# Edge sums of a graph convolution: one span of 128 nodes per step, or two spans of 64 in column halves of TensorE

## The diff under test

A step keeps its 1024 edges but has two spans (`NWIN = 2`) of 64 nodes (`WIN`), one for each half of four tiles (`WB`). A tile is compared with 64 nodes, so `inwin` is half as wide. The products of the two halves alternate: first half into PSUM partitions 0 to 63 with the left 64 columns of the array, second half into partitions 64 to 127 with the right 64 columns. All eight are issued in one place, after the units of point 2; before, four of them came after point 0. `add_window` makes two additions of 64 nodes, one behind the other, each at a place read at run time. The semaphores `s_am` and `s_agg` count two for a step.

```diff
--- before.py
+++ after.py
@@ -324,6 +324,9 @@
 
 
 NB = 3
+NWIN = 2
+WIN = P // NWIN
+WB = B // NWIN
 POINTS = 4
 MIXW = 4 + 3 * P // 32
 MLPW = 7
@@ -499,13 +502,13 @@
         ps_x = [ctx.enter_context(nc.psum_tensor(f"ps_x{x}", [P, G * P], F32)) for x in range(2)]
 
         we = sb("we", [2 * ED, D])
-        base = sb("base", [P, S1])
-        basei = sb("basei", [1, S1], I32)
+        base = sb("base", [P, S1 * NWIN])
+        basei = sb("basei", [1, S1 * NWIN], I32)
         rel = sb("rel", [W1E, S1 * B])
         far = sb("far", [P, 2])
         io = sb("io", [P, P])
         eaT = sb("eaT", [2 * ED, 2, 2, HB // 2, W1E])
-        inwin = sb("inwin", [W1E, 2, B, P])
+        inwin = sb("inwin", [W1E, 2, B, WIN])
         nsum = sb("nsum", [P, 2, D])
         iofi, first = nsum[:, 0, 0:P].bitcast(I32), nsum[0:W1E, 1, 0:P]
         xg = sb("xg", [W1E, NB, B, D])
@@ -738,7 +741,7 @@
                 def gather(k):
 
                     if k >= NB:
-                        pool.wait_ge(s_am, k - NB + 1)
+                        pool.wait_ge(s_am, NWIN * (k - NB + 1))
                         pool.sem_inc(s_pass, 1)
                     for b in range(B):
                         pool.indirect_dma_start(xg[:, k % NB, b, :], None, M["xb_dram"],
@@ -772,17 +775,19 @@
                             if j == HB // 2 - 1:
                                 t.then_inc(s_e, 1)
 
-                def add_up(k, x):
-
-                    if x == 0:
-                        pe.wait_ge(s_win, k + 1)
-                        if k >= 2:
-                            pe.wait_ge(s_agg, k - 1)
-                    pe.wait_ge(s_msg, 2 * k + x + 1)
-                    for b in range(x * HB, x * HB + HB):
-                        t = pe.matmul(ps_a[:, k % 2, 0:D], inwin[:, k % 2, b, :], xg[:, k % NB, b, :], start=(b == 0), stop=(b == B - 1), skip_group_check=True)
-                    if x == 1:
-                        t.then_inc(s_am, 1)
+                def add_up(k):
+
+                    pe.wait_ge(s_win, k + 1)
+                    if k >= 2:
+                        pe.wait_ge(s_agg, NWIN * (k - 1))
+                    pe.wait_ge(s_msg, 2 * k + 2)
+                    for j in range(WB):
+                        for w in range(NWIN):
+                            b = w * WB + j
+                            t = pe.matmul(ps_a[w * WIN:(w + 1) * WIN, k % 2, 0:D], inwin[:, k % 2, b, :], xg[:, k % NB, b, :], start=(j == 0), stop=(j == WB - 1),
+                                          tile_position=(0, w * WIN), skip_group_check=True)
+                            if j == WB - 1:
+                                t.then_inc(s_am, 1)
 
                 def turn_sums(k):
 
@@ -920,7 +925,7 @@
                         unit(u)
 
                 pe.wait_ge(s_pre, 1)
-                pe.matmul(ps_a[:, 0, 0:S1], first[:, :], M["dst1"][:, :].rearrange("e (s b) -> e s b", b=B)[:, :, 0], start=True, stop=True).then_inc(s_base, 1)
+                pe.matmul(ps_a[:, 0, 0:S1 * NWIN], first[:, :], M["dst1"][:, :].rearrange("e (m b) -> e m b", b=WB)[:, :, 0], start=True, stop=True).then_inc(s_base, 1)
                 pe.wait_ge(s_w, 32)
                 for x in range(2):
                     project(0, x)
@@ -928,14 +933,13 @@
                     if k + 1 < S1:
                         project(k + 1, 0)
                     units(k, 0)
-                    add_up(k, 0)
                     if k:
                         turn_sums(k - 1)
                     units(k, 1)
                     if k + 1 < S1:
                         project(k + 1, 1)
                     units(k, 2)
-                    add_up(k, 1)
+                    add_up(k)
                     units(k, 3)
                 turn_sums(S1 - 1)
 
@@ -943,7 +947,7 @@
             def _(act):
                 def save_sums(k):
 
-                    act.wait_ge(s_am, k + 1)
+                    act.wait_ge(s_am, NWIN * (k + 1))
                     nc.scalar.activation(nsum[:, k % 2, :], ps_a[:, k % 2, 0:D], ACT.Copy).then_inc(s_ns, 1)
 
                 def rise(k, x):
@@ -1064,28 +1068,28 @@
                 nc.vector.memset(kmax[:, :, :], -3e38).then_inc(s_blocks, 1)
                 BLOCKS = 5 + P // HD
                 dve.wait_ge(s_base, 1)
-                c.done(nc.vector.tensor_copy(base[:, :], ps_a[:, 0, 0:S1]))
+                c.done(nc.vector.tensor_copy(base[:, :], ps_a[:, 0, 0:S1 * NWIN]))
                 dve.wait_ge(s_const, 2)
                 c.done(nc.vector.tensor_copy(io[:, :], iofi[:, :]))
                 c.last()
-                c.done(nc.vector.tensor_scalar(basei[:, :], base[0:1, :], 0.0, float(N - 1), ALU.max, ALU.min))
-                c.done(nc.vector.tensor_tensor(rel[:, :].rearrange("e (s b) -> e s b", b=B), M["dst1"][:, :].rearrange("e (s b) -> e s b", b=B),
-                                               base[0:W1E, :, None].broadcast_to([W1E, S1, B]), ALU.subtract))
+                c.done(nc.vector.tensor_scalar(basei[:, :], base[0:1, :], 0.0, float(N), ALU.max, ALU.min))
+                c.done(nc.vector.tensor_tensor(rel[:, :].rearrange("e (m b) -> e m b", b=WB), M["dst1"][:, :].rearrange("e (m b) -> e m b", b=WB),
+                                               base[0:W1E, :, None].broadcast_to([W1E, S1 * NWIN, WB]), ALU.subtract))
                 c.last()
 
                 def compare(k):
 
                     if k >= 2:
-                        dve.wait_ge(s_am, k - 1)
-                    nc.vector.tensor_tensor(inwin[:, k % 2, :, :], io[0:W1E, None, :].broadcast_to([W1E, B, P]),
-                                            rel[:, k * B:(k + 1) * B][:, :, None].broadcast_to([W1E, B, P]), ALU.is_equal).then_inc(s_win, 1)
+                        dve.wait_ge(s_am, NWIN * (k - 1))
+                    nc.vector.tensor_tensor(inwin[:, k % 2, :, :], io[0:W1E, None, 0:WIN].broadcast_to([W1E, B, WIN]),
+                                            rel[:, k * B:(k + 1) * B][:, :, None].broadcast_to([W1E, B, WIN]), ALU.is_equal).then_inc(s_win, 1)
 
                 def outside():
 
                     near = M["near"][:, :]
                     c.done(nc.vector.tensor_scalar(near, rel[:, :], 0.0, None, ALU.is_ge))
                     c.last()
-                    c.done(nc.vector.scalar_tensor_tensor(near, rel[:, :], float(P), near, ALU.is_lt, ALU.mult))
+                    c.done(nc.vector.scalar_tensor_tensor(near, rel[:, :], float(WIN), near, ALU.is_lt, ALU.mult))
                     c.last()
                     c.done(nc.vector.scalar_tensor_tensor(near, M["dst1"][:, :], float(N), near, ALU.is_ge, ALU.max))
                     c.last()
@@ -1102,12 +1106,15 @@
                 def add_window(k):
 
                     dve.wait_ge(s_nt, k + 1)
-                    if k:
-                        dve.wait_ge(s_agg, k)
-                    at = nc.values_load(basei[0:1, k:k + 1], engines=[dve.engine], min_val=0, max_val=N - 1,
-                                        skip_runtime_bounds_check_because="VectorE clamped it to these bounds")
-                    here = M["zT"][:, :, bass.ds(at, P)]
-                    nc.vector.tensor_tensor(here, ps_a[:, k % 2, D:2 * D].rearrange("p (c n) -> p c n", c=KD), here, ALU.add).then_inc(s_agg, 1)
+                    sums = ps_a[:, k % 2, D:2 * D].rearrange("p (c n) -> p c n", c=KD)
+                    for w in range(NWIN):
+                        n = k * NWIN + w
+                        if n:
+                            dve.wait_ge(s_agg, n)
+                        at = nc.values_load(basei[0:1, n:n + 1], engines=[dve.engine], min_val=0, max_val=N,
+                                            skip_runtime_bounds_check_because="VectorE clamped it to these bounds")
+                        here = M["zT"][:, :, bass.ds(at, WIN)]
+                        nc.vector.tensor_tensor(here, sums[:, :, w * WIN:(w + 1) * WIN], here, ALU.add).then_inc(s_agg, 1)
 
                 def keys(part):
 
@@ -1333,7 +1340,7 @@
                         add_window(k - 1)
                     units(k, 3)
                 add_window(S1 - 1)
-                dve.wait_ge(s_agg, S1)
+                dve.wait_ge(s_agg, NWIN * S1)
                 dve.wait_ge(s_most, 1)
                 nc.vector.tensor_copy(M["rest"][:, :], far[:, 1:2]).then_inc(s_rest, 1)
                 dve.wait_ge(s_rest, 1)
```

## The program it belongs to

```python
# dst is sorted; src, dst: 100000 indices below 6250
msg  = relu(x[src] + edge_attr @ We + be)          # (100000, 256)
aggr = segment_sum(msg, dst, num_segments=6250)    # (6250, 256)
z    = x + aggr
h    = relu(z @ W1 + b1) @ W2 + b2
...                                                # norm, mixer, attention, experts
```

## Baseline

| what | value |
|---|---|
| median of three runs | 2954.41 us |
| the profiled execution's own time | 2958.44 us |
| its span | 2956.7 us |
| TensorE busy over the span | 2220.6 us, 75% |
| GpSimd busy | 1730.4 us, 59% |
| VectorE busy | 1543.3 us, 52% |
| ScalarE busy | 764.0 us, 26% |
| first and last product of `add_up` (L783) | 116.8 us and 1487.3 us |

### Its profile

The page is one execution under the profiler, slowest core; times in us unless marked ns, Lnnn a source line. Parts: engine busy times, 40 slices in busy tenths (PEclk is TensorE's granted clock), DMA queues, the critical chain, the costliest instruction groups (busy, mean ns, idle before and its releaser), DMA issues. The chain is left out here.

```text
span 2956.7 us, 32307 instructions
## 1 busy us (share of the span) xinstructions
PE 2220.6 (75%) x10560; PEld 1599.5 (54%) x10560; DVE 1543.3 (52%) x2958; ACT 764.0 (26%) x1254; POOL 1730.4 (59%) x1689
## 2 busy tenths in 40 slices
PE   2578888899999899999979679999999990000018
PEld 2355677666766666666647546666666660000006
DVE  7778566556556655565547634433333340003984
ACT  1223343233333233332324411111111110000015
POOL 2444566456656556665525367777777777775411
PEclk9688999999999999999989789999999995555559
DMA  6744456543434343433333242222222221112627
GB/s 206 246 141 123 128 149 198 196 115 115 127 116 121 114 117 113 120 113 91 96 108 113 67 102 59 54 53 53 53 52 53 53 60 17 16 17 53 217 69 321
DMA packets 273390, 320.67 MB, mean 108 GB/s; under 512 B 98529, under 2 KB 228022, under 8 KB 272216
## 3 DMA queue, kind: packets, MB, share of 16 engines
q0 software_dynamic: 68416, 133.35, 18.4%
q1 hardware_dynamic: 160280, 144.68, 16.0%
q10 hardware_dynamic: 44544, 40.69, 4.4%
HBM read 241.24 MB, written 77.32 MB: 108 GB/s over the span
## 5 line engine op out<-in xcount | busy, mean ns | idle before, releaser
L744 POOL DMA_INDIRECT c_xg<-xb_dram,src x784 | 805.9, 1028 | 560.8 <-PE ps_a L783 329.6
L2160 POOL DMA_INDIRECT er<-row_dram,gi x784 | 741.1, 945 | 240.5 <-issue 219.8
L2556 PE MATMUL ps_c<-eo,shift 128*128 128x256 f32 x294 | 68.6, 391 | 442.6 <-ACT shift L2520 438.3
L783 PE MATMUL ps_a<-c_xg,c_inwin 128*128 128x256 f32 x1568 | 391.6, 395 | 2.5 <-ACT c_xg L952 2.5
L2215 PE MATMUL ps_em<-zT_all,ew 128*128 128x512 f32 (+1 forms) x832 | 352.8, 577 | 23.8 <-DMA eb_r<-in_eb 23.5
L2234 PE MATMUL ps_en<-ew,hid 128*128 128x256 f32 x1568 | 347.0, 379 | 0.6 <-DVE deg L2350 0.6
L783 PEld LDWEIGHTS ps_a<-c_xg,c_inwin 128*128 128x128 f32 x1568 | 300.0, 197 | 81.7 <-issue 42.4
L2234 PEld LDWEIGHTS ps_en<-ew,hid 128*128 128x128 f32 x1568 | 297.9, 190 | 60.7 <-issue 23.2
L771 PE MATMUL ps_e<-c_we,c_eaT 64*128 64x256 f32 x1568 | 236.5, 422 | 115.7 <-DVE c_xg L1100 110.8
L2556 PEld LDWEIGHTS ps_c<-eo,shift 128*128 128x128 f32 x294 | 56.3, 195 | 454.6 <-issue 447.1
L2280 ACT ACTIVATE hid<-ps_em,eb 128x512 f32<-128x512 f32 (+1 forms) x208 | 137.4, 662 | 569.8 <-PE ps_em L2215 569.5
(11 more groups left out here) (292 smaller groups left out, 2801.7 us busy)
## 6 DMA issues: line engine op xcount, KB each, us to landing
c_eaT<-in_eaT SPq DMA_DIRECT2D x196, 128.0 KB
eo_dram<-eo ACTq DMA_DIRECT2D x48, 512.0 KB, 3.0
eo<-eo_dram SPq DMA_DIRECT2D x8, 2048.0 KB, 11.3
c_xg<-xb_dram,src POOLq DMA_INDIRECT x784
er<-row_dram,gi POOLq DMA_INDIRECT x784
c_xl<-xn_dram SPq DMA_DIRECT2D x24, 512.0 KB, 4.8
c_xm<-xm_dram SPq DMA_DIRECT2D x24, 512.0 KB, 4.4
erow<-c_none ACTq DMA_DIRECT2D x1, 10240.0 KB, 45.3
```

Source lines behind the costliest of these rows:

```text
L744: pool.indirect_dma_start(xg[:, k % NB, b, :], None, M["xb_dram"], bass.IndirectOffsetOnAxis(ap=M["src1"][:, k * B + b:k * B + b + 1], axi ...
L783: t = pe.matmul(ps_a[:, k % 2, 0:D], inwin[:, k % 2, b, :], xg[:, k % NB, b, :], start=(b == 0), stop=(b == B - 1), skip_group_check=True)
L2160: pool.indirect_dma_start(er[:, r, b, :], None, M["row_dram"], bass.IndirectOffsetOnAxis(ap=gi[:, r, b:b + 1], axis=0)).then_inc(s_get[r], 16)
```

## On the chip

Faster: a run takes 2.8% less time than it did.

The changed kernel takes 2869.97 us, the median of four runs (2864.73 to 2872.45), against 2954.41 us before: a ratio of 0.9719, with a 95% interval of 0.9703 to 0.9735. That is 84 us less, with some 5 us of uncertainty. I had forecast 2828 us in a range of 2770 to 2915 us.

A forecast was written before the change was run, and what follows sets the result against it. TensorE was taken to bound the convolution; overlapping column halves would save 1.8 us a step (176 us), of which about 1.3 us a step, 127 us, would reach the end: 2828 us predicted, range 2770 to 2915 us.

The forecast's parts named there:

- That column halves overlap as row halves do: Edge-sum products on TensorE: a step's eight go from about 3.9 to about 2.1 us, 176 us over 98 steps.
- That GpSimd would not take the lead: Gathers follow TensorE: eight take about 10.5 us of a 14.0 us step, leaving GpSimd some 3.5 us on average.
- That the narrower compare and the second addition about cancel: VectorE gains about 0.5 us a step by the compare, gives most back with the second addition and its run-time address.
- That 1.3 of the 1.8 us a step reach the end, 127 us: Saving left of the products' 1.8 us a step after other limits: about 1.3 us, 127 us, giving 2827 us.
- the growing wait for VectorE that the sum had named: TensorE's 110.8 us wait for VectorE's additions ahead of the projections should grow; no size given for the growth.
- The strongest way to the other side: No overlap; late burst and two chained additions delay gather-buffer release some 0.4 us a step: about 2994 us; slower: 0.08.

## Looking back

### Why the prediction was right in direction and mechanism, and where its sum fell short

**The main cause.** Products of the two column halves run in the array at the same time. TensorE is the engine that sets the pace of the edge convolution, and the products kept it busy for 192.5 us instead of 391.6 us. With spans, additions and placement of the change but full-width products that can't overlap, the kernel took 2994.4 us; with the halves it takes 2870.0 us. Of these 124 us the narrower compare accounts for some 16 us (with the compare left wide the kernel took 2885.0 us), and the halves for the rest. With the halves in use but one half's products listed behind the other's, so that only half of the overlap was left, the kernel took 2931.4 us.

**That column halves overlap as row halves do.** Right. It was inferred from the projections, which alternate between row halves and ran eight records in 1.13 us. The forecast was 3.9 to 2.1 us a step, 176 us in all. The sum over the stage is 361 to 185 us, so 176 us. Both ends were put 0.2 us a step too high (3.7 and 1.9 us were measured), and the errors cancel in the difference. Some 14 of the 176 us are clock rather than overlap.

**That GpSimd would not take the lead.** Right. With half of the gathers left out the changed kernel took 2872.1 us, no less than with all.

**That the narrower compare and the second addition about cancel.** Right within the scatter: some 16 us gained by the one (above), and 13 to 20 us lost by the other (one addition instead of two gives 2853.0 us; two spans at full width take 2994.4 us, one span with the same placement 2979.4 us).

**That 1.3 of the 1.8 us a step reach the end, 127 us.** This is the term that was mis-sized: it measured 84 / 98 = 0.86 us. The 1.3 us was a guess, not worked out from rows. In the two profiled executions 176 us less of products made the stage 90 us shorter. The other 86 us went two ways.

- TensorE's idle time rose from 129 to 182 us. 35 us of this lie ahead of the projections (107 to 142 us), the growing wait for VectorE that the sum had named.
- The rest of TensorE's list took 34 us longer, which the sum had at nothing. Some 19 us of it are the switch between full width and column halves: the full-width groups ahead of the products and behind them each take 0.1 us longer, in most steps. The other 15 us are clock, by an estimate that scales every stretch by its granted clock. Before the change the products bore 16 us of the time lost at the lower clock, after it 2 us, and the rest of the list bore the difference, so the loss as a whole stayed at some 55 us.

A kernel that keeps the old order and full width, but leaves half of the products out, takes the same 175 us from TensorE and gained 111 us (2841.5 us). Its TensorE idled for 177 us, nearly as long as with the change, and was busy for 21 us less. So about 16 us of the miss is that a plain saving of TensorE time brings 111 us and not 127 us, and of the other 27 us some 20 us, by the same scaled sums (842 us for the rest of its list, 860 us with the change), is the switch of array layout.

The new placement is not what the gain fell short by, as far as the runs show. Putting all full-width products in one place made the kernel before 27 us slower (2979.4 against 2952.2 us), all of it idle time of TensorE. But with column halves TensorE idles no more in one place (182 us) than in two (180 us), and two places are 28 us slower (2897.6 us), since TensorE is busy for 30 us more: some 20 us for a second way in and out, and the rest clock. Why one place costs idle time at full width alone stays open.

**Of the missing time, part was only order.** TensorE waited ahead of the first projection of a step while it had units to do. Moving this projection behind them gave 2795.8 us, another 74 us. The same move in the kernel before gave 2896.5 us, so in this order the change is worth 101 us (99 us by the ratios).

**The strongest way to the other side.** No overlap, and a late burst with chained additions, was put at 2994 us. A kernel with just that, two spans at full width in one place, took 2994.4 us. The number was right, and what kept it from coming was the overlap. But the way that it named, gather buffers that come free 0.4 us a step later, is not what the trace of that kernel shows: VectorE waited for gathered rows for 4.3 us there, against 3.5 us before. The runs give 27 us to the one place and 13 to 15 us to the second addition. That these add up to the price was luck.

### What to carry to other kernels

When time is taken off the leading engine, ask what it will reach sooner, and what that needs from the next engine in line: here 176 us less of products became 84 us less of kernel, and over half of the rest turned into idle time, mostly waits for a PSUM region that the other engine had yet to read. Such a wait can be cheap to move: asking for the region one block of independent work later gave 74 us, nearly as much as the array change itself. Products like these, with outputs on half of the partitions, shared the array best when neighbours in the list alternated between its halves. Ask too what the work around the changed instructions pays: a way into the column halves and out of them cost the neighbours 0.2 us here, and a second one more of the products' own time, so one run of sixteen records was better than two of eight.

### What the runs showed of the hardware

Two fp32 products with 128 x 64 weights and 256 moving columns start 7 ns apart in the two column halves, and the next pair follows after 216 ns, as the next single record does at full width. To the start of what follows, a step's sixteen records take 1.88 us when the halves alternate, 2.79 us when one half is listed behind the other, and 3.46 us at full width in one place. In the second case the second half's first record, by its length of 430 ns, starts beside the first half's fifth, ahead of three records that stand before it in the list.

A switch between full width and half arrays costs about 0.1 us each way. At full clock a group of four records of 512 moving columns takes 1.72 us to the next start between full-width groups, 1.81 us ahead of the projections in row halves, and 1.91 us between column halves and row halves.

A wait costs more than its length. The stages of the changed kernel around one of 5 us (TensorE and weight loads, VectorE, ScalarE, GpSimd; then granted clock, DMA share, GB/s):

```profile
140.00:145.00 5.00, 5.00 (x40) 3.46 (x40) 4.39 (x23) 2.51 (x4) 0.57 (x2) 1.00 0.43 150
145.00:150.00 5.00, 0.01 (x1) 0.01 (x1) 4.80 (x11) 0.10 (x1) 3.97 (x4) 0.73 0.37 84
150.00:154.00 4.00, 3.98 (x17) 3.23 (x18) 0.00 (x0) 0.96 (x1) 2.90 (x4) 0.50 1.00 290
154.00:158.00 4.00, 4.00 (x13) 1.81 (x13) 3.83 (x6) 1.68 (x3) 0.87 (x1) 0.99 0.23 68
```

```profile
150.02 2.08 PE L774 MATMUL ps_e<-c_we,c_eaT 64*128 64x256 f32 x8 [5.01 <-DVE c_xg L1104]
...
157.75 1.13 PE L774 MATMUL ps_e<-c_we,c_eaT 64*128 64x256 f32 x8
```

The first row of the timeline lies in the stretch at a granted clock of 0.50, the second in a stretch at full clock. TensorE stood idle for 5 us, the granted clock fell from 2.4 to 1.2 GHz, and the next group of eight records took 2.08 us, where the same group takes 1.13 us at full clock. The mean granted clock of the convolution is 0.96 before, 0.95 with the change and 0.97 with the late projection, which goes with the 16 us of busy time that the latter gave back.
